# The second token block of the key stage, worked off in four parts over all five accumulators

## The edit

Of the second block (index 1 in the code) TensorE takes eight chunks at a time through all five banks, four times. The sums of the first block are made after the second of these parts. ScalarE takes the second block's mean after all its squares, and VectorE centres all five banks after the last of the adds. The third block and the later ones are as before.

```diff
@@ vector_program
             rope_centred(0)
             for i in range(KVC):
                 keys_centred(0, i)
-            for s in range(1, NKN):
+            for k in range(1, 4):
+                add_squares(1, k)
+            variance(0)
+            add_squares(1, 4)
+            denominator(0)
+            rope_turn(0)
+            for k in range(5, 8):
+                add_squares(1, k)
+            keys_done(0)
+            for k in range(8, 16):
+                add_squares(1, k)
+            fold_squares(1)
+            rope_centred(1)
+            for i in range(KVC):
+                keys_centred(1, i)
+            rope_longest(0)
+            for s in range(2, NKN):
                 add_squares(s, 1)
                 add_squares(s, 2)
                 rope_centred(s)
@@ scalar_program
-                mean(s)
+                if s != 1:
+                    mean(s)
                 if s >= 1:
                     squares(s, 3)
                     chain_first(s - 1)
@@
                     for k in range(10, 16):
                         squares(s, k)
+                if s == 1:
+                    mean(1)
@@ tensor_program
-            for s in range(1, NKN):
+            for q in range(4):
+                wait_x(e, 1, 8 * q)
+                for i in (4, 0, 1, 2, 3):
+                    if q == 0:
+                        if i == 4:
+                            e.wait_ge(S["mean_done"], 2)
+                        e.wait_ge(S["z_done"], 1 if i == 4 else 2 + i)
+                    for c in range(8 * q, 8 * q + 8):
+                        mm = e.matmul(kvt[i], w_kva[:, c * 640 + i * 128:c * 640 + i * 128 + 128],
+                                      xb[1][:, c * 512:(c + 1) * 512], start=(c == 0),
+                                      stop=(c == DC - 1))
+                    if q == 3:
+                        mm.then_inc(S["kv_mm"], 1)
+                if q == 1:
+                    token_sums(0)
+
+            for s in range(2, NKN):
                 for i in (4, 0, 1, 2, 3):
                     if i == 4:
                         e.wait_ge(S["mean_done"], 2 * s)
```

## What the kernel has to compute

```python
xn = _layernorm(x)                                   # x: 2 x 4096 x 4096
q_c = rmsnorm(xn @ w_qa, g_qa)                       # 4096 -> 1536
q = q_c @ w_qb                                       # 32 heads x (128 + 64)
kv = xn @ w_kva                                      # 4096 -> 512 + 64
k_c, k_rope = rmsnorm(kv[..., :512], g_kva), rope(kv[..., 512:])
k_nope, v = split(k_c @ w_kvb)                       # 32 heads x (128 + 128)
attn = softmax(concat(q_nope, rope(q_rope)) @ concat(k_nope, k_rope).T * 192**-0.5)
x = x + (attn @ v) @ w_o + xn @ ((U * S) @ V.T).T
```

## Baseline

| | us |
|---|---|
| Median of 3 runs | 3278.34 (3230.51 to 3486.79) |
| Profiled execution, its own time | 3229.71 |
| Its span on the slowest core | 3228.2 |
| TensorE busy | 3085.2 (96%) |
| VectorE busy | 2205.0 (68%) |
| ScalarE busy | 1712.6 (53%) |
| Waits of TensorE in 60 to 260 us: for token transfers / for centring | 7.5 / 2.5 |

### Its profile

How to read it: one execution, slowest core, us unless ns; L and a number is a source line. 1 busy time by engine, 2 the same in 40 slices (tenths; PEclk the granted TensorE clock), 3 DMA queues, 4 the chain that set the end, 5 groups by cost and what they waited for, 6 DMA issues and landing times.

```text
span 3228.2 us, 67792 instructions; the slowest of 8 cores (3224.3 to 3228.2 us)
## 1 busy us (share of the span) xinstructions
PE 3085.2 (96%) x24569; PEld 1576.2 (49%) x24569; DVE 2205.0 (68%) x2212; ACT 1712.6 (53%) x1874; POOL 74.2 (2%) x143
## 2 busy tenths in 40 slices
PE   6999999989999999999999999999999999999999
PEld 2444444445555555555555555555555444444444
DVE  3677756858888888888888888888888892000000
ACT  2566211057777777777777777777777780000000
POOL 1000000000000000000000000000000000000000
PEclk8999999999999999999999999999999999999999
DMA  9777434211011011011010010110110047776651
GB/s 158 122 122 120 66 67 78 48 25 26 8 23 29 8 23 26 12 23 23 12 26 16 18 26 8 23 29 8 23 26 12 18 106 173 144 141 142 147 124 53
DMA packets 43003, 184.23 MB, mean 57 GB/s; under 512 B 5056, under 2 KB 5056, under 8 KB 32192
## 3 DMA queue, kind: packets, MB, share of 16 engines
q0 software_dynamic: 19504, 130.59, 24.8%
q1 hardware_dynamic: 23184, 49.31, 4.6%
HBM read 285.81 MB, written 24.64 MB: 96 GB/s over the span
## 4 chain that ended last, share of the span: by engine, by line
PE 83%; DVE 7%; issue 4%; ACT 3%; DMA 1%; another core or an unknown queue 0%; DVEq 0%; POOL 0%; ACTq 0%; POOLq 0%
PE sdps L1129 19%; PE sps L1129 16%; PE outps L1380 14%; PE avps L1129 10%; PE kvps L1104 8%; PE kvps L1081 7%; DVE acc L742 4%; PE outps L1395 3%; PE sdps L1131 2%; ACT PT L1028 2%; PE sps L1131 2%; DMA w_kva<-wkva 1%; PE avps L1131 1%; DVE qsin L658 1%; DVE gbuf L706 1%
## 5 line engine op out<-in xcount | busy, mean ns | idle before, releaser
L1028 ACT ACTIVATE PT<-sps,gbuf 128x1024 bf16<-128x1024 f32 x1024 | 1138.4, 1113 | 364.1 <-PE sps L1131 310.8
L742 DVE TENSOR_TENSOR acc<-acc,PT 128x1024 f32<-128x1024 f32 x960 | 1172.5, 1221 | 77.0 <-ACT PT L1028 23.4
L1129 PE MATMUL sps<-qnope,kring 64*128 64x512 bf16 x2048 | 764.2, 376 | 13.2 <-ACT PT L1028 8.2
L1131 PE MATMUL avps<-PT,vring 64*128 64x512 bf16 x2048 | 770.6, 376 | 0.0
L1129 PE MATMUL avps<-PT,vring 64*128 64x512 bf16 x2048 | 769.1, 376 | 1.3 <-PE avps L1131 1.1
L1131 PE MATMUL sps<-qnope,kring 64*128 64x512 bf16 x2048 | 767.9, 377 | 0.0
L1380 PE MATMUL outps<-wo,oT 128*128 128x512 bf16 x2048 | 452.6, 379 | 0.0
L1131 PE MATMUL sps<-qr,kr 64*128 64x512 bf16 x1024 | 385.3, 376 | 0.0
L1129 PE MATMUL sps<-qr,kr 64*128 64x512 bf16 x1024 | 384.8, 376 | 0.0
L823 DVE TENSOR_TENSOR stage<-outps,xres 128x512 f32<-128x512 f32 x64 | 44.3, 692 | 495.6 <-PE outps L1380 410.4
L1129 PEld LDWEIGHTS avps<-PT,vring 64*128 64x128 bf16 x2048 | 190.5, 93 | 278.6 <-issue 195.8
(11 more groups left out here) (183 smaller groups left out, 3761.6 us busy)
## 6 DMA issues: line engine op xcount, KB each, us to landing
wo<-wo POOLq DMA_DIRECT2D x8, 4096.0 KB, 37.0
xb<-xt POOLq DMA_DIRECT2D x28, 1024.0 KB, 21.6
ring<-wqv POOLq DMA_DIRECT2D x20, 1024.0 KB, 9.8
wq_sb<-wq POOLq DMA_DIRECT2D x16, 1152.0 KB, 10.2
xres<-xo SPq DMA_DIRECT2D x64, 256.0 KB, 4.8
out<-stage SPq DMA_DIRECT2D x64, 256.0 KB, 3.6
uT<-u POOLq DMA_DIRECT2D x8, 1024.0 KB, 11.3
o_st<-oTt SPq DMA_DIRECT2D x30, 256.0 KB, 2.0
```

The source lines that it names most:

```text
L742: e.tensor_tensor(acc[:], PT[(J - 1) % 4][:] if J % 32 == 1 else acc[:], PT[J % 4][:], ALU.add).then_inc(S["acc_done"], 1)
L1028: e.activation(PT[I % 4][:], s_ps[:, I % 2 * 1024:(I % 2 + 1) * 1024], AF.Exp, scale=C.SCALE, bias=gbias[p % 2]).then_inc(S["exp_done"], 1)
L1129: m0 = e.matmul(to0, w0[0:64, :], x0[0:64, :], start=start, stop=stop, skip_group_check=True)
L1131: m1 = e.matmul(to1, w1[64:128, :], x1[64:128, :], start=start, stop=stop, skip_group_check=True)
```

## Measured

The kernel needs nearly the same time, 0.49% more.

| | before | after |
|---|---|---|
| Median, 20 executions each, us | 3231.15 (3229.46 to 3709.84) | 3255.44 (3228.50 to 3738.99) |
| Ratio, 95% interval | | 1.0049 (1.0026 to 1.0072) |
| Profiled execution, its own time, us | 3229.71 | 3254.07 |
| TensorE busy, slowest core, us | 3085.2 (96%) | 3102.3 (95%) |

What follows compares the result with a forecast made beforehand. TensorE hardly waits after the second block, so that block's end was taken to shift the kernel's end one for one. 120.3 + 1.5 - 124.2 = 2.4 us gained, counted from 3229.71: 3228 us, range 3220 to 3280.

Steps and rivals of the forecast that it cites:

- the second block's products end near 111.4: TensorE, second block: started at 72.98, with 1 to 2 us for the reduced clock, its products would end near 111.4.
- frees the banks only near 120.3: VectorE, second block: banks come free only when centred, behind all squares; this put the third block's start at 120.3.
- TensorE idles near 9 us: TensorE, between the second block's products and the third block's start: an idle time of near 9 us.
- the 12.8 us won: TensorE, second block: 40 matmuls per landing would end its products some 12.8 us earlier.
- Three terms of the sum: Second block's end: 120.3 (third block's start) + 1.5 (lower clock) - 124.2 (block's end before) = 2.4 us gained.
- The restart: TensorE, third block: its start was put at 120.3, after folding and the rope centring.
- The lower clock behind it: TensorE, behind the idle time before the third block: 1.5 us allowed for a lower clock.
- the gain was counted from 124.20: Second block before the change: its end was taken as 124.20, where its last bank is centred.
- A fourth term: TensorE, second block's start at 72.98: 1 to 2 us allowed for the reduced clock.
- all later blocks keep their pace: Blocks after the second: they were to keep their pace, so the 2.4 us gained would remain.

## Looking back

### Why the prediction was wrong

**The forecast of the schedule came near, in part by luck.** It forecast 3228 us, a gain of 2.4 us. It said that the second block's products end near 111.4, that the block's centring, now behind all its squares, frees the banks only near 120.3, that TensorE idles near 9 us in between, and that 2.4 us remain of the 12.8 us won. Measured on an unfallen core: products done at 109.75, restart at 119.20, 9.45 us of idling, and VectorE's centring of the fourth block's first bank 1.9 us earlier than before (167.70 against 169.61). Executions in which no core falls took 1.9 us less than before in the first measurement (3228.78 against 3230.66), 2.8 and 2.5 us less in two later series (3229.88 against 3232.66, 3230.11 against 3232.58).

Three terms of the sum were off by 0.6 to 1.1 us each. The restart came at 119.20 instead of 120.3. The lower clock behind it cost 2.1 us instead of 1.5. And the gain was counted from 124.20, where the second block's last bank was centred before, though TensorE took up the third block near 123.1: the products of its first bank ended at 130.03, and 32 products take 6.9 us at full clock. Put right, the sum is 119.2 + 2.1 - 123.1 = 1.8 us gained. The errors nearly cancel, and that is luck. A fourth term had little weight: 1 to 2 us were allowed for a lower clock at the second block's start, but on this core the granted clock was 1.00 from 73 to 100 us, where the same core of the kernel before had 0.75 (core 5 still lost 1.6 us there: 80 products in 19.04 instead of 17.43 us).

**What failed is the step "all later blocks keep their pace".** It priced the stop with its own length and 1.5 us for the restart, as if the clock could only dip for a moment. In 10 of the 15 undisturbed executions of the measurement at least one pair of neighbouring cores was some 26 us longer. The trace of one of them shows how: the two cores came out of the stop, worked 3 to 4 us at the lower level (0.50) and 4 to 5 us at full clock, and then fell to a granted clock of 0.81 from 126 to nearly 288 us. 162 us at 0.83 of the pace cost them 26 us (3252.5 against 3226.1 us), and the slowest core is the metric. This is the main cause of the measured outcome: the medians were 3255.44 us after and 3231.15 us before, where the schedule alone would have given a gain of 2 us.

**That the change brings the fall is shown, that it needs the stop is likely.** Count pairs of neighbouring cores in undisturbed groups of four. The changed kernel had 14 of 70 pairs fallen in the measurement and 4 of 16 in one later series. Of the kernel before, beside it, only the times are known in the first, with none near 3255 us. In the second it had 0 of 58 pairs fallen, and 0 of 242 in all three later series. With 44 unused matmuls put in the place of the 9.5 us stop, and nothing else changed, none of 40 pairs fell in that later series on the same chip, where the changed kernel had its 4 of 16. If the filling made no difference, this would come about once in two hundred times. Over everything measured it is 0 of 76 pairs with the stop filled and 18 of 168 with it open, but 36 of the 76 and 82 of the 168 come from series in which nothing fell. The filled kernel does the same dense work from 73 to 110 us and more after it, so the density of the work alone is as unlikely a cause. Nor is a return from the lower level to unbroken work enough: the kernel before made one behind its second block (granted clock 0.50 from 92 to 94 us, 1.00 from 96 us on) and never fell.

**How often it falls stays open.** The same changed kernel had 14 of 70 pairs fallen, then 0 of 42, 4 of 16 and 0 of 40, the second and third on the same chip. Whether a stop falls as readily without the dense block ahead of it (a 9.9 us stop put into the kernel before: 0 of 50 pairs) and whether 4.7 us are short enough (22 unused matmuls in the stop: 0 of 74 pairs) isn't told either, since the changed kernel beside these runs showed no fall. Nor is it shown what makes two neighbours fall together; by each core's own time their clocks fell in the same 2 us slice, but the records don't align the cores with each other.

**Whose level this is.** The Trainium skill, "TensorE: Matmul & The Clock Gate", Part 1, describes a peak-current limiter that takes a whole die to 13/16 of the clock, 81.2%, once three of its cores run dense matmuls, and holds it while the load lasts. The level agrees with the 0.81 here. In the profiled execution the rest doesn't: only two of four cores fell, they came back to 1.00 after 162 us under the same load, and six other cores did that dense work at 1.00 throughout. By that rule both kernels would be held there for good, in every execution; the measurement decides. The rule's own case did occur in some of the executions left out of the counts, in either kernel: four cores of one group at a mean clock of 0.814 to 0.821 (3738.99 us, changed kernel) and of 0.813 to 0.817 (3749.24 us, kernel before). No trace of these was kept. That the fall of a pair is this limiter, set off by the load's step at the restart, is an inference from the level and from the series in which filling the stop went with no fall.

### What to carry to other kernels

Adding up waits is not enough when a change turns several short waits into one stop of about 10 us. Here the restart cost about 2 us on top, already behind a stop of 4.7 us, and in two of four series the stop went with a long fall of the clock that cost many times the gain. Where a core must wait, it can pay to keep TensorE at work through it (unused products cost nothing here and gained 2.9 us), or to move the work that it waits for, here the centring, ahead of what may come later; the second was not tried. And where some executions on eight cores are longer, read spans and clocks core by core: a median says only whether more than half were hit.

### What the runs showed of the hardware that had not been expected

- A granted clock of 0.81, between the two levels of 1.2 and 2.4 GHz, on two neighbouring cores at once, from 126 to nearly 288 us, under a load that ran at 1.00 on the other six cores and later on these two. In a second profiled execution another pair had it for about as long, from between 127 and 128 to between 288 and 290 us.
- The same kernel on the same chip showed it in 0 of 42 pairs in one series and in 4 of 16 in another. A single series can miss an effect that decides the median of the next.
- Unused matmuls in a stop made the kernel faster, from 3229.88 to 3227.01 us, although the wait for VectorE was left as it was.
